# Graph network on one core: normalisation and dense stage in one block by halves of the nodes, at two places, and a source table of 936 tiles

**Trace summary.** The page is one execution under the profiler, slowest core; times in us unless marked ns, Lnnn a source line. Parts: engine busy times, 40 slices in busy tenths (PEclk is TensorE's granted clock), DMA queues, the critical chain, the costliest instruction groups (busy, mean ns, idle before and its releaser), DMA issues. The chain is left out here.

```text
span 5915.5 us, 120628 instructions
## 1 busy us (share of the span) xinstructions
PE 4499.4 (76%) x30315; PEld 3539.3 (60%) x30477; DVE 3426.0 (58%) x12716; ACT 2770.8 (47%) x5761; POOL 2977.9 (50%) x3092
## 2 busy tenths in 40 slices
PE   0124777777753877777738999999999599999997
PEld 0113777777752877777735555444444477777776
DVE  8613555565566776666677777200000578877777
ACT  4012444444431544444436666100000388888887
POOL 1776777777744777777710000000000177777775
PEclk9967999999986999999979999899999799999998
DMA  1011222222232222222202333555655255555554
GB/s 37 14 32 35 54 54 54 54 54 54 54 32 55 53 54 54 54 54 54 54 11 94 144 138 143 194 189 191 210 190 199 89 148 148 149 148 147 147 147 129
DMA packets 313905, 579.21 MB, mean 98 GB/s; under 512 B 73024, under 2 KB 218385, under 8 KB 313521
## 3 DMA queue, kind: packets, MB, share of 16 engines
q1 hardware_dynamic: 203328, 333.09, 17.0%
q0 software_dynamic: 110192, 242.20, 17.0%
HBM read 473.50 MB, written 102.37 MB: 97 GB/s over the span
## 5 line engine op out<-in xcount | busy, mean ns | idle before, releaser
L1436 POOL DMA_INDIRECT rings<-tab,stage_idx x2720 | 2650.6, 974 | 848.3 <-issue 814.7
L2027 PE MATMUL bs_a<-rings,slab_ab 128*128 128x512 bf16 (+1 forms) x3728 | 1071.2, 370 | 16.6 <-DMA rings<-adjacency 10.5
L1741 ACT ACTIVATE slab_ab<-a_x 128x512 f32<-128x512 f32 x460 | 274.7, 597 | 1444.7 <-PE a_x L1709 1369.6
L1421 POOL COPY stage_idx<-dst_idx 128x40 int32 (+1 forms) x44 | 16.0, 363 | 1713.8 <-POOLq L2143 1696.4
L1648 DVE SCALAR_TENSOR_TENSOR slab_acc<-slab_acc,slab_ab,a_o 128x129 f32 x1840 | 638.5, 347 | 397.5 <-PE a_o L1727 318.9
L1707 PE MATMUL a_x<-quarter,rings 128*128 128x128 f32 x3680 | 853.4, 315 | 0.0
L1706 PE MATMUL a_x<-far_bf,slab_ab 128*128 128x128 bf16 x1840 | 415.1, 226 | 523.7 <-issue 291.5
L1709 PE MATMUL a_x<-own,quarter 128*128 x3680 | 750.7, 288 | 0.0
L2027 PE MATMUL bs_a<-rings,slab_h 128*128 128x512 bf16 (+1 forms) x1844 | 678.9, 370 | 8.0 <-DMA rings<-adjacency 7.0
L1707 PEld LDWEIGHTS a_x<-quarter,rings 128*128 128x128 f32 x3680 | 590.2, 202 | 24.9
L1709 PEld LDWEIGHTS a_x<-own,quarter 128*128 128x128 f32 x3680 | 593.6, 203 | 0.0
(11 more groups left out here) (418 smaller groups left out, 7442.5 us busy)
## 6 DMA issues: line engine op xcount, KB each, us to landing
rings<-adjacency SPq DMA_DIRECT2D x182, 896.0 KB
adjacency<-rings SPq DMA_DIRECT2D x91, 896.0 KB, 3.5
rings<-in_edge_t SPq DMA_DIRECT2D x880, 64.0 KB
rings<-tab,stage_idx POOLq DMA_INDIRECT x2720
tab<-rings SPq DMA_DIRECT2D x52, 131.0 KB
tab<-rings SPq DMA_DIRECT2D x26, 256.0 KB, 2.1
grouped<-slab_acc POOLq DMA_INDIRECT x245
out<-slab_x SPq DMA_DIRECT2D x1, 3072.0 KB
```

What stands on the lines that cost most here:

```text
L1436: pool.indirect_dma_start(out=place[:, slot, k, :], out_offset=None, in_=table, in_offset=bass.IndirectOffsetOnAxis(ap=stage_idx[:, half * ...
L2027: last = pe.matmul(ap[q % 2][:, 0:w], part[:, i * P:(i + 1) * P], counts[:, 0:w], start=(i == 0 and k == 0), stop=(i == BLKS - 1 and k == 2))
```

**Timings so far.**

| what | value |
|---|---|
| time, median of 3 runs | 5918.02 us (5917.47 to 5924.4) |
| the profiled execution, its time and span | 5918.14 us, span 5915.5 us |
| granted TensorE clock, mean | 0.927 |
| PE busy | 4499.4 us (76%) |
| VectorE busy | 3426.0 us (58%) |
| GpSimd busy | 2977.9 us (50%) |
| ScalarE busy | 2770.8 us (47%) |

**Task.**

```python
edge_index = jnp.stack([src, dst])
h = jnp.maximum(_layernorm(x, axis=-1), 0.0)
x = x + _L0_gnn_ref(h, edge_index, ...)      # attention, softmax over the edges of one source
h = jnp.maximum(_layernorm(x, axis=-1), 0.0)
x = x + _L1_gnn_ref(edge_index, h, ...)      # attention, softmax over the edges of one destination
h = jnp.maximum(_layernorm(x, axis=-1), 0.0)
x = x + _L2_gnn_ref(h, edge_index, ...)      # three rounds of sums over neighbours
h = jnp.maximum(_layernorm(x, axis=-1), 0.0)
x = x + _L3_gnn_ref(h, edge_index, edge_attr_128, ...)   # gated messages with edge features

def _L0_gnn_ref(x, edge_index, W, a):
    h = x @ W.T
    e = leaky((h @ a[:128])[src] + (h @ a[128:])[dst])
    v = jnp.exp(e - row_max[src])
    row_sum = jax.ops.segment_sum(v, src, num_segments=N)
    row_sum = jnp.where(row_sum == 0, 1.0, row_sum)
    return jax.ops.segment_sum((v / row_sum[src])[:, None] * h[dst], src, num_segments=N)
```

**Patch.**

- A class `HalvedNorm` splits the norm into pieces for the first 26 and the last 26 node blocks. `score_rows` takes the place of `f0`, `n1` and `d1` in one block: the first half is divided, normalised and scaled, then the 26 dense steps run, and VectorE does the pieces of the second half ahead of its steps 1, 2, 3, 5 and 6. `both_ends` does the same for `n3` and `d3`, with the pieces ahead of steps 1, 2, 4 and 6 and the clearing of the sums ahead of step 9 (it stood ahead of step 0). These steps are now written out instead of looped.
- `TILES0` goes from 960 to 936, so that `a0` has 234 steps instead of 240. 234 is no multiple of the ring of ten, so the last four steps and the ones of the lag are written out behind the loop, and the gathers of the last 14.
- In the prelude of `a1` the copies of the turned windows out of PSUM go from VectorE to ScalarE (`on_scalar`), and the clearing of `a1` goes ahead of the last small copies.

```diff
 KEYS = GROUPS * GROUP
 NET = 1024
 PER_TILE = P // GROUP
-TILES0 = 960
+TILES0 = 936
 BATCHES0 = TILES0 // U
 MOST0 = 1040
 SLOTS = MOST0 * PER_TILE
...
-    for s in range(count, count + lag):
+    for s in range(max(head, count // ring) * ring, count + lag):
         peeled(s)
...
+        class HalvedNorm:
+
+
+
+            def __init__(self, tag):
+                self.chain, self.centered, self.squared, self.varied, self.rooted, self.ready = (
+                    sem(f"{tag}_{n}") for n in ("chain", "centered", "squared", "varied", "rooted", "ready"))
+                self.halves = (slice(0, NB // 2), slice(NB // 2, NB))
+                self.sq = blocks(slab_b)
+                self.mean, self.var, self.std, self.inv = (stats[:, i, :] for i in range(4))
+                self.wide = lambda a: a.unsqueeze(2).to_broadcast([P, NB // 2, D])
+                self.links = 0
+
+            def link(self, dve, ins):
+                self.links += 1
+                ins.then_inc(self.chain, 1)
+                dve.wait_ge(self.chain, self.links)
+
+            def mean_of(self, dve, i):
+                part = self.halves[i]
+                self.link(dve, dve.tensor_reduce(self.mean[:, part], x_v[:, part, :], AX.X, ALU.add))
+                self.link(dve, dve.tensor_scalar(self.mean[:, part], self.mean[:, part], 1.0 / D, None, ALU.mult))
+
+            def center(self, dve, i):
+                part = self.halves[i]
+                dve.tensor_tensor(h_v[:, part, :], x_v[:, part, :], self.wide(self.mean[:, part]), ALU.subtract
+                                  ).then_inc(self.centered, 1)
+
+            def square(self, act, i):
+                part = self.halves[i]
+                act.wait_ge(self.centered, i + 1)
+                act.activation(self.sq[:, part, :], h_v[:, part, :], ACT.Square).then_inc(self.squared, 1)
+
+            def variance(self, dve, i):
+                part = self.halves[i]
+                dve.wait_ge(self.squared, i + 1)
+                self.link(dve, dve.tensor_reduce(self.var[:, part], self.sq[:, part, :], AX.X, ALU.add))
+                dve.tensor_scalar(self.var[:, part], self.var[:, part], 1.0 / D, 1e-5, ALU.mult, ALU.add
+                                  ).then_inc(self.varied, 1)
+
+            def root(self, act, i):
+                part = self.halves[i]
+                act.wait_ge(self.varied, i + 1)
+                act.activation(self.std[:, part], self.var[:, part], ACT.Sqrt).then_inc(self.rooted, 1)
+
+            def scale(self, dve, i):
+                part = self.halves[i]
+                dve.wait_ge(self.rooted, i + 1)
+                self.link(dve, dve.reciprocal(self.inv[:, part], self.std[:, part]))
+                dve.scalar_tensor_tensor(h_v[:, part, :], h_v[:, part, :], 0.0, self.wide(self.inv[:, part]),
+                                         ALU.max, ALU.mult).then_inc(self.ready, 1)
+
+        def score_rows(tag, table, weight, bias, own_column, finish, pool_program):
+
+
+            norm = HalvedNorm(f"{tag}_n")
+            staged, turned, copied = sem(f"{tag}_staged"), sem(f"{tag}_turned"), sem(f"{tag}_copied")
+            produced, evacuated = sem(f"{tag}_produced"), sem(f"{tag}_evacuated")
+            stored = [sem(f"{tag}_stored{r}") for r in range(2)]
+            pair = lambda at, w: [rows[:, at + r * 512:at + r * 512 + DB * w].rearrange("p (u f) -> p u f", u=DB)
+                                  for r in range(2)]
+            stage, tsb, oring = pair(0, D), pair(1024, P), pair(2048, W_ATT)
+            trows = table.rearrange("(b p) f -> p b f", p=P)
+            with ExitStack() as local, nc.Block(no_gpsimd_drain=True) as block:
+                beside(block, pool_program)
+                tp = [local.enter_context(nc.psum_tensor(f"{tag}_tp{r}", [P, DB, P], F32)) for r in range(2)]
+                op = [local.enter_context(nc.psum_tensor(f"{tag}_op{r}", [P, DB, 256], F32)) for r in range(2)]
+
+                @block.scalar
+                def _(act):
+                    norm.square(act, 0)
+                    norm.root(act, 0)
+                    for s in range(DBATCHES + 1):
+                        r = s % 2
+                        if s < DBATCHES:
+                            act.wait_ge(norm.ready, 1 if s < DBATCHES // 2 else 2)
+                            if s >= 2:
+                                act.wait_ge(turned, s - 1)
+                            act.activation(stage[r], h_v[:, s * DB:(s + 1) * DB, :], ACT.Copy).then_inc(staged, 1)
+                        if s >= 1:
+                            act.wait_ge(turned, s)
+                            if s >= 3:
+                                act.wait_ge(produced, s - 2)
+                            act.activation(tsb[1 - r], tp[1 - r][:], ACT.Copy).then_inc(copied, 1)
+                        if s == 5:
+                            norm.square(act, 1)
+                        if s == 6:
+                            norm.root(act, 1)
+
+                @block.tensor
+                def _(pe):
+                    for s in range(DBATCHES + 1):
+                        r = s % 2
+                        if s < DBATCHES:
+                            pe.wait_ge(staged, s + 1)
+                            if s >= 2:
+                                pe.wait_ge(copied, s - 1)
+                            for u in range(DB):
+                                last = pe.transpose(tp[r][:, u, :], stage[r][:, u, :], ident[:])
+                            last.then_inc(turned, 1)
+                        if s >= 1:
+                            pe.wait_ge(copied, s)
+                            if s >= 3:
+                                pe.wait_ge(evacuated, s - 2)
+                            for u in range(DB):
+                                last = pe.matmul(op[1 - r][:, u, 0:W_ATT], tsb[1 - r][:, u, :], weight[:, :],
+                                                 start=True, stop=True)
+                            last.then_inc(produced, 1)
+
+                @block.vector
+                def _(dve):
+                    finish(dve, norm, 0)
+                    norm.mean_of(dve, 0)
+                    norm.center(dve, 0)
+                    norm.variance(dve, 0)
+                    norm.scale(dve, 0)
+                    wide_bias = bias[:, 0:W_ATT].unsqueeze(1).to_broadcast([P, DB, W_ATT])
+                    for q in range(DBATCHES):
+                        if q == 1:
+                            finish(dve, norm, 1)
+                        if q == 2:
+                            norm.mean_of(dve, 1)
+                        if q == 3:
+                            norm.center(dve, 1)
+                        if q == 5:
+                            norm.variance(dve, 1)
+                        if q == 6:
+                            norm.scale(dve, 1)
+                        r = q % 2
+                        dve.wait_ge(produced, q + 1)
+                        if q >= 2:
+                            dve.wait_ge(stored[r], (q - r) * 8)
+                        dve.tensor_tensor(oring[r], op[r][:, :, 0:W_ATT], wide_bias, ALU.add)
+                        dve.tensor_tensor(own[:, q * DB:(q + 1) * DB], op[r][:, :, own_column],
+                                          bias[:, own_column:own_column + 1].to_broadcast([P, DB]), ALU.add
+                                          ).then_inc(evacuated, 1)
...
         def both_ends(tag, table, target, sums):
...
-                    def step(s, r):
-                        if within(s, DBATCHES):
+                    norm.square(act, 0)
+                    norm.root(act, 0)
+                    for s in range(DBATCHES + 2):
+                        r = s % 2
+                        if s == 4:
+                            norm.square(act, 1)
+                        if s == 6:
+                            norm.root(act, 1)
+                        if s < DBATCHES:
+                            act.wait_ge(norm.ready, 1 if s < DBATCHES // 2 else 2)
                             if past(s, 2):
                                 act.wait_ge(turned, s - 1)
-                            act.activation(stage[r], h_v[:, bass.ds(s * DB, DB), :], ACT.Copy).then_inc(staged, 1)
-                        if past(s, 1) and within(s, DBATCHES + 1):
+                            act.activation(stage[r], h_v[:, s * DB:(s + 1) * DB, :], ACT.Copy).then_inc(staged, 1)
+                        if past(s, 1) and s < DBATCHES + 1:
                             q = s - 1
                             act.wait_ge(turned, q + 1)
                             if past(s, 3):
...
-                    dve.memset(sums, 0.0)
+                    norm.mean_of(dve, 0)
+                    norm.center(dve, 0)
+                    norm.variance(dve, 0)
+                    norm.scale(dve, 0)
                     bias = biases["td"][:, :].unsqueeze(1).to_broadcast([P, DB, wide])
 
-                    def step(q, r):
-                        here = bass.ds(q * DB, DB)
```

(142 more changed lines are left out.)

**Outcome.**

| | before | after |
|---|---|---|
| median | 5918.83 us (4 runs) | 5869.76 us (4 runs, 5866.57 to 5872.46) |
| span of the profiled execution | 5915.5 us | 5867.3 us |

The account below looks back on a forecast made before the run. Each place is bound differently: GpSimd's gathers in the first attention, VectorE between the attentions and in the prelude. Gains of 30 + 8 + 12 + 0 = 50 us give 5868 us, 8 chances in 10 between 5852 and 5885.

Parts of the forecast that it names:

- The first attention: First attention: GpSimd's gathers set the pace, one per 1.254 us; six steps of 5.0 us fewer take away 30 us.
- Norm and dense stage at the second attention: Between the attentions: dense steps start at 1770, but the second half's 22 us stand inside steps 1 to 6; 8 us earlier.
- The prelude: Second attention's prelude: casts on ScalarE hide behind PE's turns, put at 4 to 5 us per run; 12 us gained.
- three times 3.2: Prelude: part of the 12 us, 3.2 us saved on each of three runs of four casts moved off VectorE.
- the clearing under the last turns: Prelude: part of the 12 us, 2 us from clearing under PE's last turns.
- The last edge pass: Last pass's norm and dense steps: start 12 us earlier, but 21 us of pieces and clearing and ScalarE's square and root offset it; about 0.
- The other side: Tiles by source: above 936, ordering falls back to 832 column scatters, some 1,040 us more, near 6,900 us; slower overall 0.03.
- the 928 estimated: Source table: tiles this graph needs, from 106,250 edges, 1.5 pads per each of 128 x 49 groups, half a tile per block.

**Why the time came out as forecast, and which terms did not.**

The main cause of the 49 us (5918.83 to 5869.76) is the source table of 936 instead of 960 tiles: with that part alone the kernel took 5875.84 us against 5916.27, 40.4 us less. By the traces before and after, the halves of the nodes in the norm and dense stage ahead of the second attention gave 9.4 us, the prelude with its copies on ScalarE gave 8.5 us, and the halves at the last edge pass took 9.6 us back. The forecast, 5868 us as 30 + 8 + 12 + 0, came within 2 us of the time by luck: two terms were too small (30 for 40.1 and 8 for 9.4, together 11.5 us) and two too kind (12 for 8.5 and 0 for a loss of 9.6, together 13.1 us), and the misses nearly cancel.

**The first attention: forecast 30 us, measured 40.** The step was that GpSimd sets the pace, so that six steps of 5.0 us go. That half is right: the last of its gathers starts at 1680.8 instead of 1711.9 us, 31.1 us earlier. What failed is pricing a padding tile like any other. All 128 lanes of such a tile read the same row of the table, and DMA, not GpSimd, then sets the pace. Before the change the mean busy share of the DMA engines is 0.24 until 1675 us and 0.92 from 1680 to 1712 us, while the bytes fall from 54 to 41 GB/s, and VectorE's sums come 6.66 us apart:

```profile
1692.84 0.35 DVE L1648 SCALAR_TENSOR_TENSOR slab_acc<-slab_acc,slab_ab,a_o 128x129 f32 x1 [3.68 <-PE a_o L1727]
...
1699.50 0.35 DVE L1648 SCALAR_TENSOR_TENSOR slab_acc<-slab_acc,slab_ab,a_o 128x129 f32 x1 [3.39 <-PE a_o L1727]
```

A gather of one row thus costs 6.66 / 4 = 1.66 us against 1.25 us of issue, and 24 of them less are 24 x 1.66 = 40 us. Six traces with 936 tiles give 36 to 40 us for the first attention, so the agreement to 0.1 us is partly luck. GpSimd's ring runs up to ten steps ahead, so the slower DMA did not show in its own rows, which were the ones that the forecast had read; it showed in the time from the last gather to the end, 32.0 us before and 23.0 us after (22.1 to 24.8 us in the six traces with 936 tiles). With the rows of the last 24 tiles made different, and all 960 tiles kept, the DMA share was 0.19 over these tiles and that time was 17.9 us. The total of that kernel did not leave its interval (ratio 0.9986 to 1.0005): of the 14.1 us, 7.5 were lost because its last gather started that much later, with a median gather of 952 instead of 944 ns. What took the rest in most of its ten runs is not known.

**Norm and dense stage at the second attention: forecast 8 us, measured 9.4.** The step was that the first half is ready 20 us sooner, but that the second half's 22 us of VectorE then stand inside dense steps with about 1.3 us of slack each. The trace agrees: from the first division to the first staging copy it is 27.2 us (1703.80 to 1731.00) instead of 46.7 (1743.90 to 1790.60), 19.5 us less, and of these 10.1 are given back in the steps. The time from the first division to the first prelude operation was 97.1 to 99.9 us in three traces without the halves and 89.6 to 90.6 in five with them, so 7 to 10 us is as close as this part is known. No run changed this stage alone.

**The prelude: forecast 12 us, measured 8.5.** The step was that the casts hide behind PE's turns once they are on ScalarE. It failed in the size of a copy: I took ScalarE for quick, and the copy takes 1.79 us there and 1.78 on VectorE (7.15 / 4 and 7.11 / 4). Both write 392 two-byte numbers 16 bytes apart. VectorE prepares the index windows in pieces of four groups, and PE turns (transposes) these groups into two banks in alternation. Its third and fourth turn therefore each wait for a copy, and only the last two copies are hidden:

```profile
1804.97 7.15 ACT L1708 ACTIVATE late<-a_x 128x392 bf16<-128x392 f32 x4 [18.01 <-PE a_x L1722]
...
1806.93 1.11 PE L1722 MATMUL a_x<-ident,slab_ab 128*128 128x128 f32 x4 [1.21 <-ACT late L1708]
...
1808.67 1.12 PE L1722 MATMUL a_x<-ident,slab_ab 128*128 128x128 f32 x4 [0.63 <-ACT late L1708]
...
1809.83 0.69 DVE L1670 TENSOR_SCALAR slab_ab<-slab_ab 128x1024 int32<-128x1024 int32 x1 [6.19 <-PE a_x L1722]
```

So VectorE's wait between two pieces became 6.2 us where I had put 4 to 5. The three large pieces together became 5.9 us shorter (50.5 to 44.6), where the forecast had three times 3.2; the rest, 2.5 us, is near the 2 us forecast for the clearing under the last turns. With the numbers written one behind another a copy took 0.50 us, PE's turns followed each other without waiting for a copy, and VectorE's wait was 3.89 us. The Trainium skill, SBUF — State Buffer, section "Door 1: The DMA port swizzle", puts lines of 16 bytes in this memory, says that consecutive accesses within a line run at full bandwidth, and that each access to a new line pays. By that rule these copies pay at every number. The two runs agree: 1.79 us with a new line for every number, 0.50 us without; no step in between was tried.

**The last edge pass: forecast about 0, measured 9.6 us slower.** The step named both effects, pieces that push PE's steps back and a square that holds up ScalarE's copies, and sized them against a start that is 12 us earlier. The start came (18.7 instead of 30.7 us from the first reduction to the first staging copy), but 21.6 us were given back in the steps. With this stage put back as it was and the rest of the change kept, it took 86.1 us again. ScalarE first waits for the centring, then squares, and only then makes the copies that PE waits for:

```profile
4592.05 2.98 ACT L1328 ACTIVATE slab_ab<-slab_h 128x3328 f32<-128x3328 f32 x1 [6.51 <-DVE slab_h L1322]
...
4595.47 0.69 PE L1497 MATMUL d_t<-ident,rings 128*128 128x128 f32 x2 [8.61 <-ACT rings L1475]
...
4597.73 1.06 PE L1506 MATMUL d_s<-w_ts,rings 128*128 128x256 f32 x2
...
4599.69 0.69 DVE L1538 TENSOR_TENSOR slab_ab<-d_d,b_td 128x512 f32<-128x512 f32 x1 [6.40 <-PE d_d L1508]
...
4600.60 0.59 PE L1506 MATMUL d_s<-w_ts,rings 128*128 128x256 f32 x2
```

PE stood idle for 8.61 us and then ran at the lower of its clock's two levels, 1.2 GHz (granted clock 0.50 from 4595.5 to 4599 us; two products in 1.06 us instead of 0.59 at 2.4 GHz), and VectorE waited 6.40 us for it. With the square and the root behind the copies PE's wait was 4.79 us, products of 1.06 us still followed it, and the stage took 91.1 instead of 95.7 us. The other half is the clearing of the sums. It had stood where VectorE waits for the first product anyway; ahead of step 9 its 5.6 us come while PE waits for VectorE:

```profile
4616.88 5.61 DVE L1533 MEMSET slab_acc<- 128x6656 f32 x1 [1.34 <-issue]
...
4623.50 1.19 PE L1506 MATMUL d_s<-w_ts,rings 128*128 128x256 f32 x2 [4.58 <-DVE slab_ab L1538]
```

Put back at the start, on top of the other move, it brought the stage to 85.7 us and the kernel to 5858.46 us, against 86.1 us for the stage before the change. So the halves gain next to nothing here even when placed well, 0.4 us: the 12 us of the earlier start are given back in the steps, into which VectorE's work of the second half moves. Which engine's work in them takes the 12 us back was not isolated. The Trainium skill, PSUM — Partial Sum Buffer, section "Engine vs sequencer instructions", says that the queues of ScalarE and VectorE are strict FIFO; the trace agrees, for no copy passes the waiting square.

**The other side.** The way to a slower kernel was that more than 936 tiles are needed and the ordering falls back. It did not happen: the DMA share rises about 30 gathers ahead of the last of 960, and about 6 ahead of the last of 936, so this graph's edges fill about 930 tiles, next to the 928 estimated.

What stays open: where in the path of a gather the same row is slow, why another build of the same gathers runs 8 ns apart, and what makes unchanged stretches differ by some us from one trace to the next (1189 to 1195 us behind the last pass's dense stage).

**What to carry to other kernels.**

Padding is not free work of average price: look at what addresses it reads, and read the price of a stage's last steps from the engine that ends them, not from the one that issues ahead with a deep ring. Splitting a serial stage into halves pays only what fits into the slack of the engine that then carries both, and every piece put into an in-order queue belongs behind the copies that another engine waits for. A copy whose price is its write pattern keeps that price when it moves to another engine.

**What the runs showed of the hardware.**

- Gathers in which all 128 lanes read one row of 524 bytes held the DMA engines at a share of 0.92 with 1.66 us each; gathers of different rows, one per 1.25 us, held them at 0.19 to 0.24. Why is not known.
- A copy of 128x392 numbers from PSUM to bf16 took 1.79 us on ScalarE and 1.78 us on VectorE with the writes 16 bytes apart, and 0.50 us on ScalarE with the writes adjacent.
- The median gather of the first attention took 944 ns in seven of the eight builds and 952 ns in one; there the last of the 960 started 7.5 us later, more than half of the 14.1 us that the same run took off the stage's tail.
